# Dense groups of neighbouring blocks between the attention units, and the rotary exchange by plain moves

### What does this kernel compute?

```python
xn = _layernorm(x)
# attention
K, Q, V = jnp.split(xn @ W_kqv.T, 3, axis=-1)          # heads of 64
Q, K = _rope(Q), _rope(K)
scores = jnp.where(causal, Q @ K.T / 8, min)
att = softmax(scores) @ V @ W_o.T
# feed-forward
x_prev = shift(xn, 1 token)
xr = mu_r * xn + (1 - mu_r) * x_prev ; xk = mu_k * xn + (1 - mu_k) * x_prev
ffn = sigmoid(xr @ W_r.T) * (square(relu(xk @ W_k.T)) @ W_v.T)
return x + att + ffn
```

### What was edited?

All dense groups (eight matmuls of 512 columns each: K, Q, V, O for the output projection, R, F, G for the feed-forward, S and T for the sums of the layer norm) form one list, and each is given a step in one line of 64 steps per block. In the 64 attention steps of block b run the last quarter of its own K, Q, V, the output projection of block b - 1, the feed-forward of b, the layer norm of b + 1 and three quarters of the K, Q, V of b + 1. The wait of all scores for the whole projection is replaced by one for each quarter of the heads. Only the first quarter of block 0 runs ahead of the line, only the last output projection behind it.

The rotary exchange is now four plain moves (SyncE) for each quarter of the heads and two GpSimd additions, written straight into the tiles that the scores read. Keys stay in the partitions in which their projection leaves them (in every other block their weight columns have the two heads of a pair exchanged); for J > 0 a second, turned copy of the queries is made by two moves a quarter. GpSimd also takes the centring and scaling of the layer norm and the token differences from VectorE. Every set of units is now 4 units (was 8 for J < 2). Weights come in one tensor laid out as they are loaded. The probability slots are 1024 columns (6), two of them for a unit with J > 1.

The diff, cut to its core:

```diff
...
+NSLOT = 4
+NPB = 6
+NPT = 5
+NATT = 9
+LAG = (5, 5, 4, 4)
+DUR = 2
+WK = (1, 1, 2, 2)
...
+def heads_groups(b, c):
+    return [("K", b, 2 * c), ("K", b, 2 * c + 1), ("Q", b, 2 * c), ("Q", b, 2 * c + 1),
+            ("V", b, 2 * c), ("V", b, 2 * c + 1)]
+
+
+def eight(kind, b, lo=0, hi=8):
+    return [(kind, b, i) for i in range(lo, hi)]
+
+
+def stage_groups(b):
+    out = []
+    if b == 0:
+        for c in (1, 2, 3):
+            out += heads_groups(0, c)
+        out += eight("R", 0) + eight("F", 0, 0, 4) + [("S", 1, 0)] + eight("F", 0, 4, 8) + [("T", 1, 0)] + eight("G", 0)
+    else:
+        out += heads_groups(b, 3) + eight("O", b - 1) + eight("R", b, 0, 4)
+        if b + 1 < NBLK:
+            out += [("S", b + 1, 0)]
+        out += eight("R", b, 4, 8) + eight("F", b)
+        if b + 1 < NBLK:
+            out += [("T", b + 1, 0)]
+        out += eight("G", b)
+    if b + 1 < NBLK:
+        for c in (0, 1, 2):
+            out += heads_groups(b + 1, c)
+    return out
+
+
+def group_step(k, n):
+
+    return k if k < 14 else 14 + 50 * (k - 14) // (n - 14)
+PRO = [("S", 0, 0), ("T", 0, 0)] + heads_groups(0, 0)
+EPI = eight("O", NBLK - 1)
+DENSE = list(PRO)
+STEP = [-1] * len(PRO)
+for _b in range(NBLK):
+    _g = stage_groups(_b)
+    for _k in range(len(_g)):
+        DENSE.append(_g[_k])
+        STEP.append(64 * _b + group_step(_k, len(_g)))
...
+DELAY = (1,1,0,0)
+ON_ACT = "RFV"
...
+def dense_bank(n):
+    if STEP[n] >= 0 and STEP[n] < END and (STEP[n] // 64) % NJ >= 2:
+        return 7
+    return (7, 4, 5)[n % 3]
...
+        def swap(b, c):
+
+            k = 4 * b + c
+            e.wait_ge(v_d, V_D[NUM[("Q", b, 2 * c + 1)]])
+            if k > 0:
+                e.wait_ge(g_rope, 2 * k)
+            for o in (0, 32, 64, 96):
+                e.dma_start(out=kw3[o:o + 32, :, :], in_=ks3[o ^ 32:(o ^ 32) + 32, :, :]).then_inc(d_sw, 16)
+
+        def dup(b, c):
+            e.wait_ge(g_rope, 2 * (4 * b + c) + 2)
+            for r in (0, 64):
+                e.dma_start(out=qd4[64 - r:128 - r, 2 * c:2 * c + 2, 1, :], in_=qd4[r:r + 64, 2 * c:2 * c + 2, 0, :]
+                            ).then_inc(d_dup, 16)
...
-        def rope(b, first, call, rot, d_sem):
-
-            for hf in range(2):
-                e.wait_ge(v_kq, 16 * b + first + 4 * hf + 4)
-                for blk in range(4):
-                    o, i = 32 * blk, 32 * (blk ^ 1)
-                    e.dma_start(out=rot[o:o + 32, 4 * hf:4 * hf + 4, :], in_=call[i:i + 32, 4 * hf:4 * hf + 4, :],
-                                accum_op=OP.add).then_inc(d_sem, 16)
...
+        def rope(b, c):
+            k = 4 * b + c
+            e.wait_ge(d_sw, 64 * (k + 1))
+            for q in range(2):
+                dst = (qd4[:, 2 * c:2 * c + 2, 0, :] if q else kt4[:, 2 * c:2 * c + 2, b % NJ, :])
+                e.tensor_tensor(out=dst, in0=dst, in1=kw3[:, 2 * q:2 * q + 2, :], op=OP.add).then_inc(g_rope, 1)
...
-        def k_moves(b):
-            J = b % NJ
-            e.wait_ge(d_kr, 128 * (b + 1))
-            for par in range(2):
-                e.dma_start(out=kt4[64 * (J % 2):64 * (J % 2) + 64, par::2, J // 2, :],
-                            in_=krot[64 * par:64 * par + 64, :, :]).then_inc(d_km, 16)
-
-        def q_moves(b):
-            e.wait_ge(d_qr, 128 * (b + 1))
-            for half in range(2):
-                for par in range(2):
-                    e.dma_start(out=qd3[64 * half:64 * half + 64, par::2, :],
-                                in_=qrot[64 * par:64 * par + 64, :, :]).then_inc(d_qm, 16)
-
...
+        for n in range(len(PRO)):
+            dense(n, 0)
+            dense(n, 1)
+        e.wait_ge(g_init, 4)
+        for g in range(END):
+            b, st = g // 64, g % 64
+            if g < 64 * NBLK:
+                scores(b, st, 0)
+            for S, part in PV_AT[g]:
+                pv(S, part)
+            if g < 64 * NBLK and b % NJ == 3:
+                scores(b, st, 1)
+            for n in AT[g]:
+                dense(n, 0)
+            for n in AT[g]:
+                dense(n, 1)
...
+            elif k in "KQ":
+                c, i = x // 2, x % 2 + (2 if k == "Q" else 0)
+                if x % 2 == 0 and k == "K":
+                    e.wait_ge(d_map, 16 * (b + 1))
+                    e.wait_ge(d_sw, 64 * (4 * b + c))
+                if k == "K":
+                    e.tensor_tensor(out=ks3[:, i, :], in0=src, in1=smap, op=OP.mult)
+                    e.tensor_tensor(out=kt4[:, x, b % NJ, :], in0=src, in1=cmap, op=OP.mult).then_inc(v_d, 1)
+                else:
+                    e.scalar_tensor_tensor(out=ks3[:, i, :], in0=src, scalar=0.125, in1=smap,
+                                           op0=OP.mult, op1=OP.mult)
+                    e.scalar_tensor_tensor(out=qd4[:, x, 0, :], in0=src, scalar=0.125, in1=cmap,
+                                           op0=OP.mult, op1=OP.mult).then_inc(v_d, 1)
+            elif k == "G":
+                e.wait_ge(a_d, A_D[NUM[("R", b, x)]])
+                e.scalar_tensor_tensor(out=rt3[:, x, :], in0=rt3[:, x, :], scalar=1.0, in1=src,
+                                       op0=OP.add, op1=OP.mult).then_inc(v_d, 1)
             else:
-                e.tensor_copy(xn_ap[:, 0::513], xtail[:]).then_inc(v_ln, 1)
...
+            if k == "R":
+                if b > 0:
+                    e.wait_ge(d_y[x // 2], 16 * b)
+                e.activation(rt3[:, x, :], src, AF.Tanh, scale=0.5).then_inc(a_d, 1)
+            elif k == "F":
+                e.activation(xr3[:, x, :], src, AF.Relu, scale=float(np.sqrt(0.5))).then_inc(a_d, 1)
             else:
-                e.activation(f13[:, n - 8, :], bank(f_bank(b, n)), AF.Relu).then_inc(a_f, 1)
+                c, t = x // 2, 4 * (b % NJ) + 2 * (x % 2)
+                if b == NJ and x % 2 == 0:
+                    e.wait_ge(p_pv, 2 * (16 * (b - 1) + 4 * c + 3) + 2)
+                e.activation(vt3[:, t:t + 2, 256 * c:256 * c + 256], src.rearrange("p (t d) -> p t d", t=2), AF.Copy
+                             ).then_inc(a_d, 1)
...
```

More of the change, by code:

```diff
@@ new lines, with evac_step, evac_count @@
+DELAY = (1,1,0,0)
+AT = [[n for n in range(len(DENSE)) if STEP[n] == g] for g in range(END)]
+ON_ACT = "RFV"
+def evac_step(n):
+    return STEP[n] + DELAY[STEP[n] // 64 % NJ]
+EVAC_AT = [[n for n in range(len(DENSE)) if 0 <= STEP[n] < END and evac_step(n) == g] for g in range(END)]
+def evac_count(n, act):
+    return sum(1 for g in DENSE[:n + 1] if (g[0] in ON_ACT) == act)
+V_D = [evac_count(n, False) for n in range(len(DENSE))]
+A_D = [evac_count(n, True) for n in range(len(DENSE))]
+def dense_bank(n):
+    if STEP[n] >= 0 and STEP[n] < END and (STEP[n] // 64) % NJ >= 2:
+        return 7
+    return (7, 4, 5)[n % 3]
@@ new lines, with before_in_bank @@
+BANK = [dense_bank(n) for n in range(len(DENSE))]
+def before_in_bank(n, bk):
+    last = -1
+    for m in range(n):
+        if BANK[m] == bk:
+            last = m
+    return last
+LOADS = [n for n in range(len(DENSE)) if DENSE[n][0] not in "ST" and DENSE[n][2] % 2 == 0]
+LOAD_OF = {}
+for _i, _n in enumerate(LOADS):
+    LOAD_OF[_n] = _i
+    LOAD_OF[_n + 1] = _i if DENSE[_n + 1][0] == DENSE[_n][0] else None
+for _n in range(len(DENSE)):
+    _k, _b, _x = DENSE[_n]
+    if _k not in "ST":
+        LOAD_OF[_n] = LOADS.index(NUM[(_k, _b, _x - _x % 2)])
@@ L40, in chunks_before, with w_index, w_val @@
+LAST_OF = [NUM[(DENSE[n][0], DENSE[n][1], DENSE[n][2] + 1)] for n in LOADS]
+def w_index(n):
+    k, b, x = DENSE[n]
+    return (28 if k == "K" and b % 2 else 4 * "KQVRFGO".index(k)) + x // 2
+def w_val(i):
+    return 16 * (i // NSLOT + 1)
+CASTS = [w_index(LOADS[i]) for i in range(len(LOADS))]
+CASTS = [w for i, w in enumerate(CASTS) if w not in CASTS[:i]]
 def chunks_before(b):
@@ L50, in parts_before, with unit, p_pos, p_unit @@
     return sum(64 * parts(i) for i in range(b))
[L53 to L61, removed]
-    J = b % NJ
[L64 to L67, removed]
+def unit(u):
+    s, r = u // 4, u % 4
+    return 2 * (s // 2) + r // 2, 2 * (s % 2) + r % 2, r % 2, r // 2
 def pv_start(b, s):
-    J = b % NJ
-    return (s + 1) * UN[J] - 1 + LAG[J]
+    return 64 * b + 4 * (s + 1) - 1 + LAG[b % NJ]
 def rec_step(b, s):
[L76 to L102, removed]
+    return 64 * b + 4 * (s + 1) + 1
+def p_pos(b, u):
+    return sum(64 * WK[i % NJ] for i in range(b)) + WK[b % NJ] * u
+def p_unit(pos):
+    b = 0
+    while pos >= 64 * WK[b % NJ]:
+        pos -= 64 * WK[b % NJ]
+        b += 1
+    return 64 * b + pos // WK[b % NJ]
+def t_pos(b, s):
+    return sum(16 * WK[i % NJ] for i in range(b)) + WK[b % NJ] * s
+def t_set(pos):
+    b = 0
+    while pos >= 16 * WK[b % NJ]:
+        pos -= 16 * WK[b % NJ]
+        b += 1
+    return 16 * b + pos // WK[b % NJ]
+def p_val(U):
+    return 16 * (U // NPB + 1)
+def dups(b, c):
+    return sum(4 for i in range(b) if i % NJ) + c + 1
+PV_AT = [[(S, g - pv_start(S // 16, S % 16)) for S in range(16 * NBLK)
```

(195 more changed lines are left out.)

694 lines of the change are left out of this document (288 added, 406 removed).

### Where does the old version spend its time?

One profiled execution on the slowest core, in us unless ns is written; L12 is line 12 of the kernel. 1 busy time (PEld: TensorE's weight loads), 2 busy tenths in 40 slices (PEclk: granted clock), 3 DMA queues, 4 the chain that ended last, 5 costly groups with the idle time before them and its releaser, 6 DMA issues.

```text
span 2173.8 us, 28713 instructions; the slowest of 8 cores (2144.8 to 2173.8 us)
## 1 busy us (share of the span) xinstructions
PE 1444.9 (66%) x8576; PEld 653.5 (30%) x8576; DVE 1175.5 (54%) x1632; ACT 812.6 (37%) x1568; POOL 371.1 (17%) x485
## 2 busy tenths in 40 slices
PE   4527685767577685677648777577857768566655
PEld 1312233223333233222224223322333323322222
DVE  4403463575466663666556245456746676456653
ACT  0014303641266403665421331265126640356542
POOL 4303311220111210010202130122111121001000
PEclk8768787998899786777769887899879989778777
DMA  9999968998999968888859656999789996789774
GB/s 133 194 168 167 156 179 176 181 175 159 203 181 191 172 175 178 169 151 158 145 99 247 129 118 179 197 182 181 182 193 177 192 172 175 170 149 175 139 140 105
DMA packets 716277, 364.76 MB, mean 168 GB/s; under 512 B 616784, under 2 KB 678240, under 8 KB 715104
## 3 DMA queue, kind: packets, MB, share of 16 engines
q1 hardware_dynamic: 669056, 297.89, 66.6%
q0 software_dynamic: 47072, 65.03, 19.2%
HBM read 184.56 MB, written 31.46 MB: 99 GB/s over the span
## 4 chain that ended last, share of the span: by engine, by line
DMA 28%; PE 27%; SPq 19%; issue 10%; DVE 8%; ACT 6%; POOL 1%; another core or an unknown queue 1%; DVEq 0%; ACTq 0%; POOLq 0%
DMA pt<-pbuf 13%; SPq L266 12%; PE ps L490 7%; DMA qdup<-pt 6%; PE ps L444 5%; PE ps L429 5%; PE ps L513 5%; DMA pt<-pt 4%; SPq L274 4%; PE ps L467 3%; DVE nm L653 2%; DMA wtmp<-wkqvt 2%; ACT pbuf L735 2%; DMA wtmp<-wrt 2%; DVE pt L614 2%
## 5 line engine op out<-in xcount | busy, mean ns | idle before, releaser
L653 DVE TENSOR_REDUCE nm<-ps 128x1 f32<-128x128 f32 (+11 forms) x384 | 389.0, 1020 | 474.9 <-PE ps L472 387.1
L467 PE MATMUL ps<-ktil,qdup 64*128 64x512 bf16 (+3 forms) x1280 | 286.7, 398 | 427.3 <-DMA qdup<-pt 181.8
L735 ACT ACTIVATE pbuf<-ps,nm 128x128 bf16<-128x128 f32 (+11 forms) x384 | 364.9, 953 | 458.7 <-DVE nm L653 333.0
L490 PE MATMUL ps<-f,wbuf 128*128 128x512 bf16 x1536 | 472.9, 425 | 47.7 <-POOL f L339 23.3
L513 PE MATMUL ps<-pt,vtok 128*64 128x256 bf16 (+2 forms) x2048 | 202.5, 340 | 186.2 <-DMA pt<-pbuf 161.0
L467 PEld LDWEIGHTS ps<-ktil,qdup 64*128 64x128 bf16 x1280 | 72.7, 96 | 719.5 <-issue 718.8
L444 PE MATMUL ps<-xn,wbuf 128*128 128x512 bf16 x1024 | 232.1, 388 | 24.7 <-DMA wbuf<-wtmp 12.5
L739 ACT ACTIVATE pbuf<-ps,nm 128x1024 bf16<-128x1024 f32 x128 | 142.5, 1113 | 244.0 <-DVE ps L663 243.4
L775 ACT ACTIVATE vtok<-ps 128x256 bf16<-128x256 f32 x128 | 49.1, 383 | 472.4 <-PE ps L456 472.4
L663 DVE TENSOR_SCALAR_CACHE_REDUCE ps<-ps,nm 128x640 f32<-128x640 f32 (+3 forms) x128 | 139.9, 1093 | 140.1 <-PE ps L467 80.0
L513 PEld LDWEIGHTS ps<-pt,vtok 128*64 128x64 bf16 x2048 | 126.0, 130 | 228.7 <-issue 216.1
(11 more groups left out here) (60 smaller groups left out, 1310.9 us busy)
## 6 DMA issues: line engine op xcount, KB each, us to landing
wbuf<-wtmp SPq DMA_DIRECT2D x224, 512.0 KB, 5.4
pt<-pt POOLq DMA_DIRECT2D x128, 128.0 KB, 7.3
qdup<-pt SPq DMA_DIRECT2D x32, 512.0 KB, 12.7
y<-f POOLq DMA_DIRECT2D x8, 2048.0 KB, 7.9
xn<-x POOLq DMA_DIRECT2D x8, 1024.0 KB, 13.2
ktil<-pt SPq DMA_DIRECT2D x16, 512.0 KB, 11.2
pt<-pbuf SPq DMA_TRANSPOSE x512, 4.1
f<-x POOLq DMA_DIRECT2D x16, 512.0 KB, 11.4
```

The costliest lines, as they stand in the source:

```text
L467: mm = e.matmul(ps[:, co:co + N], qs, kt4[r:r + 64, h, chn // 2, 0:N], start=True, stop=not D)
L490: mm = e.matmul(bank(f_bank(b, n)), wb3[i % NSLOT][:, ci, 128 * fc2:128 * fc2 + 128], rhs[:, ci, :], start=(ci == 0), stop=(ci == CH - 1))
L653: e.tensor_reduce(out=nm[:, u:u + 1], in_=ps[:, co:co + kext], axis=AX.X, op=OP.max, negate=True).then_inc(v_max, 1)
L735: e.activation(P[:, 0:kext], ps[:, co:co + kext], AF.Exp, bias=nm[:, u:u + 1], scale=1.0, accum_out=l0[:, u:u + 1]).then_inc(a_exp, 1)
```

### How fast was the old version?

| what | value |
|---|---|
| time, median of 3 | 2158.35 us (2155.96 to 2160.94) |
| profiled execution, slowest core | span 2173.8 us |
| TensorE matmul busy | 1444.9 us (66%) |
| VectorE busy | 1175.5 us (54%) |
| ScalarE busy | 812.6 us (37%) |
| GpSimd busy | 371.1 us (17%) |
| DMA moved | 364.76 MB, 168 GB/s |
| mean granted TensorE clock | 0.819 of full speed |

### What was predicted before the run?

Each block was estimated by its busiest resource, mostly TensorE, with J = 3 set by the maximum, exp and score-bank loop. Eight blocks 1780 + prologue and delay 140 + end 25 = 1945 us, range 1840 to 2070.

### Did it help?

The kernel now needs 12.5% less time.

The kernel takes 1885.55 us, median of 3 runs (1884.92 to 1889.49), where it took 2158.35 us: a ratio of 0.8745 (95% interval 0.8727 to 0.8763), 272.8 us less. The profiled execution spans 1883.0 us on its slowest core (1852.8 to 1883.0 us over the eight).

The account below looks back on a forecast made before the run.

Parts of the forecast that it names:

- dense work fills the gaps of the attention stages and the exchange leaves the path: Attention stages of every block: each takes in some 57 us of dense work, and the exchange no longer holds up TensorE.
- what the prediction read as gaps: Attention stages before: TensorE busy for 88 of 119 us with J = 0, 125 of 186 with J = 2, 176 of 278 with J = 3.
- 160 us for a block with J = 0, 190 with J = 1, 235 with J = 2: Whole blocks: TensorE 88 + 57 = 145 us, with gaps 160; 125 + 57 = 182, with VectorE coupling 235; J = 1 between.
- 305 us for J = 3, twice: Blocks with J = 3: 278 us set by the maximum, exp and score-bank loop; TensorE needs 233; single-bank coupling brings 305.
- 305 + 25 = 330: Last block and kernel end: 305 us for a block with J = 3, and 25 us for the end.
- the sum of 1945: Whole kernel: eight blocks 1780 us, prologue and delay 140, end 25, together 1945 us.
- a set of four blocks: Blocks with J = 0, 1, 2 and 3: 890 us together, taken twice as 1780 us for all eight.
- 140 us for the start and the delay of the weight casts: Start: attention begins earlier, but weight casts fill the DMA queues; 140 us for prologue and delay together.
- DMA as the shared risk: All blocks: share already 0.58 to 1.03; transposes, weight loads and moves now compete all the time, though fewer bytes move.
- The stated way to the slower side: Late probability transposes make products with V and free slots wait; J = 2 or 3 steps grow a microsecond: 2200 us; slower 0.09.
- GpSimd's new work as of no account: Off the path: GpSimd gains perhaps 40 us of additions and norm work a block, on a busy time of 29.
- the single bank of the dense groups: J = 2 and 3: VectorE takes turns with TensorE at this bank, part of the estimates of 235 and 305 us.

### Why was the prediction right, and which of its terms were off?

What made the kernel faster is above all that nothing waits between blocks any more. From a block's last row maximum to the next block's first there were 88 to 97 us, 57 of them a solid stretch of TensorE work, some 20 a standstill for the exchange, the rest the tail of the attention; now there are 0.6 to 4.7 us, 620 us less over the seven boundaries. The units (the 64 attention steps of a block) give 392 us of that back, and the first of them starts 62 us sooner, so the mean of the profiled spans falls by 290 us.

An estimate of the parts, with 1.77 us for a dense group: of the 636 us between the blocks, 396 were the work of 224 groups and 240 were standstill and tail, of which 16 are left. That is 223 of the 290 us. The start gives 31 us, after taking off the 18 groups that moved from it into block 0. The last 37 us are what the gaps of the attention steps took in, net: 41 us in block 3, 18 in the five other blocks from 1 to 6, 28 in block 7, less 50 lost in block 0.

- **The mechanism: dense work fills the gaps of the attention stages and the exchange leaves the path.** Both halves are shown, and the second carried more than the first. With the keys, queries and values of each next block in one row again (287 us of TensorE work) the kernel was 131 us slower: so much do the gaps take in with all else as changed. Set against the kernel before they took in only 37 us net, with J = 2 nothing. The difference is there before this work joins the units: with the row, the units of blocks 1 to 7 are 130 us longer than before for 62 more groups (110 us), and block 0's are 106 us longer for 18 (32 us). What makes them so was not taken apart. With the first scores then also waiting for the last of the exchange the kernel was another 65 us slower, and in that wait TensorE was busy for 1.15 of 11 us. Part of what the prediction read as gaps was the tail: it took 119 and 278 us for the attention stages with J = 0 and 3, and their 64 units took 107 and 263.
- **160 us for a block with J = 0, 190 with J = 1, 235 with J = 2.** Close. 155.9 us in block 4 (J = 0), 178.1 and 182.5, 230.4 and 231.8 were measured, from first maximum to first maximum. Adding the dense work to TensorE's busy time and allowing for gaps was a fair way to size J = 0, where TensorE is busy for 144 of 155 us.
- **305 us for J = 3, twice.** This is the term that was off most. It was built as the attention stage of 278 us, tail and all, and 27 us more for the dense work. Block 3 took 283.9 us: 263 for its units as before, 16 more for the dense work in them, 5 to the next block. TensorE's clock rose from 0.72 to 0.90, so attention and dense work together kept it busy for 203 us, not 233 (the prediction did allow for less at a better clock). Block 7 took 247.7 us to its last maximum and another 40.5 to the end of the kernel, 288 together, where 305 + 25 = 330 were put: it has no next block whose keys, queries, values and layer norm could stand in it. So the two blocks with J = 3 came out 21 and 42 us shorter, 63 of the 79 us by which the sum of 1945 exceeds the mean of the cores (1866 us; the slowest core, which the time of 1885.55 us goes by, is 17 us above that mean in the profile). The sum doubled a set of four blocks without asking what the last one still has to do.
- **140 us for the start and the delay of the weight casts.** 90.6 us passed to the first row maximum, and block 0 took 68.6 us more than block 4, which has the same J: 159 us. The term was too small by 19. The trace fits the reason given for it: the last weight cast is issued at 255 us, inside block 0 (90 to 320 us), and TensorE waits in that block for 47 us for transposed probabilities, 27 of them at one go, where it waits for 10 us in block 4. No kernel without the casts was run, so their price is not shown.
- **DMA as the shared risk.** Its share is about 1 in most blocks after the change (0.87 to 1.10), and still the bytes do not set the time: with half of each weight load left out, 17% of all bytes, the kernel took only 2.5% less. The stated way to the slower side, transposes late behind other moves, came in block 0 alone: TensorE waited for transposed probabilities before their product with V for 109 us in the whole kernel, 47 of them in block 0, and for 161 us in the kernel before.
- **GpSimd's new work as of no account.** It has 46 us more to do in a block (75 in place of 29), where 40 were put, and TensorE waits for it for 20 us in the whole kernel. But the prediction gave all of the gain to the order of the work, and the new method of the exchange has a share of its own: with the accumulating moves put back alone the kernel was 49 us slower. With the centring, scaling and differences back on VectorE it was 22 us slower.

These parts do not add up. One by one (the row, the wait, the accumulating exchange, the norm work on VectorE) they make 131 + 65 + 49 + 22 = 267 of the 273 us, which looks like a complete account. Undone all together they cost 355 us, and the kernel is then 3.9% slower than the one before; so the rest of the change loses time, some 80 us with the four parts undone, and why stays open. What ties the parts is, by the chain, the exchange: where it hides between units its method is worth 49 us, and where everything waits for it exchange and norm work together cost 12.6 to 21.6 us at every boundary, 139 us in all.

What stays open is what sets the pace with J = 2. TensorE is busy there for 177 of 230 us, VectorE for 148, the DMA share is 1.03, and 24 dense groups (42 us) taken out shortened the units by 32 and 36 us although TensorE had gaps before. The prediction blamed the single bank of the dense groups; waits on it are small in the trace (TensorE for VectorE's evacuation of keys 9.3 us, of gated feed-forward groups 4.9 and of output groups 4.8 in block 6), and no kernel changed it. On the chain through this block stand TensorE's dense groups with 20%, SyncE's issuing of the transposes with 13% and the row maxima on VectorE with 9.5%; none of these was changed alone either.

### What carries over to other kernels?

Where two kinds of stages take turns, cut the time at an event that each block has (here its row maxima) and look at what lies between: that part can go nearly whole, while work pushed between the units comes back at anything from a fourth (J = 3) to all of its cost (J = 2). How full its engine is does not foretell it: TensorE was busy for 72% and 77% of these two blocks after the change. A sum over blocks has to treat the first and the last one by themselves. And a part's worth taken with all others in place says little about its worth without them: a chain that hides is much cheaper than the same chain where all wait for it.

### What did the runs show of the hardware?

- TensorE's granted clock follows how the work is spread. Over the span it was 0.896 of full speed with the dense groups between the units, 0.84 with the same matmuls but keys, queries and values in a row, and 0.819 in the kernel before. In the dense stages before it was 0.97 to 1.00, in the rows 0.97 and 0.89, and in the standstill behind a dense stage 0.54 to 0.59, near the lower of the two levels (1.2 of 2.4 GHz); with J = 3 it was 0.72 before and 0.90 after. The attention matmuls gain from it too: the same 1280 matmuls of the scores took 398 ns each in the mean before and 370 after. In all, TensorE was busy 67 us less for more matmuls. The Trainium skill ("TensorE: Matmul & The Clock Gate", "What's actually happening") names the same two levels and calls the slow one the default that activity releases. The traces agree: 0.54 to 0.59 in the stretches without work, up to 1.00 in the dense ones.
- A DMA share near 1.0, even 1.10, is no proof that the DMA engines set the time: 17% fewer bytes brought 2.5%.
- An accumulating move of 64 KB took 5.1 or 7.6 us to land (keys, queries; medians), a plain move of 128 KB 3.5 us in the same place of the program. Four of the accumulating moves took GpSimd 3.45 us to issue.
